# A two-layer transformer with routed experts on one core: stores of the sorted outputs begun by ScalarE, weight loads alone on SyncE, two transposes moved up, and the attention order remade

**Trace summary.** One profiled execution on the slowest core, in us unless ns is written; L12 is line 12 of the kernel. 1 busy time (PEld: TensorE's weight loads), 2 busy tenths in 40 slices (PEclk: granted clock), 3 DMA queues, 4 the chain that ended last, 5 costly groups with the idle time before them and its releaser, 6 DMA issues.

```text
span 1104.7 us, 26510 instructions
## 1 busy us (share of the span) xinstructions
PE 1016.2 (92%) x9529; PEld 484.4 (44%) x9529; DVE 872.0 (79%) x1341; ACT 763.8 (69%) x1434; POOL 531.1 (48%) x858
## 2 busy tenths in 40 slices
PE   4679899999999999999999999999989999797897
PEld 2324243434344434444444443344333333487776
DVE  7788789989899889888888889888988895152365
ACT  3137678877778886677687688887877788754421
POOL 3415352225366357645756654224473763530673
PEclk9659999999999999999999999999999998999999
DMA  4421421112211311221121121111201204256522
GB/s 120 134 66 59 138 81 37 31 31 78 78 31 54 93 59 31 59 60 31 43 75 31 51 64 35 31 31 31 60 16 37 67 21 107 62 171 191 160 71 84
DMA packets 65780, 74.84 MB, mean 68 GB/s; under 512 B 12176, under 2 KB 44176, under 8 KB 65552
## 3 DMA queue, kind: packets, MB, share of 16 engines
q1 hardware_dynamic: 61712, 66.10, 20.8%
q0 software_dynamic: 3072, 6.30, 1.9%
q10 hardware_dynamic: 864, 0.74, 0.3%
HBM read 50.55 MB, written 26.21 MB: 69 GB/s over the span
## 4 chain that ended last, share of the span: by engine, by line
PE 71%; DVE 8%; ACT 7%; issue 5%; SPq 3%; DMA 3%; POOL 2%; ACTq 1%; DVEq 0%; POOLq 0%
PE psum L773 23%; PE psum L750 14%; PE psum L718 10%; ACT probs L1044 5%; DVE block_max L1403 5%; PE psum L715 4%; PE psum L736 3%; PE psum L793 3%; PE psum L938 3%; PE psum L929 3%; PE psum L804 2%; PE psum L783 2%; PE psum L973 1%; PE psum L986 1%; DMA q_rows<-shift_t 1%
## 5 line engine op out<-in xcount | busy, mean ns | idle before, releaser
L1044 ACT ACTIVATE probs<-psum 128x512 f32<-128x512 f32 x1152 | 611.4, 604 | 181.3 <-PE psum L750 179.6
L1403 DVE TENSOR_REDUCE block_max<-psum 128x8 f32<-128x1024 f32 x576 | 673.5, 1218 | 72.7 <-PE psum L718 68.7
L750 PE MATMUL psum<-q_rows,k_rows 50*128 50x512 bf16 (+3 forms) x1536 | 325.9, 331 | 17.3 <-ACT probs L1044 8.7
L773 PE MATMUL psum<-probs,vg 128*32 128x512 f32 (+3 forms) x3072 | 326.6, 503 | 12.6 <-POOL probs L1293 7.5
L1293 POOL TENSOR_SCALAR_AFFINE_SELECT probs<-probs 128x512 f32<-128x512 f32 (+1 forms) x320 | 173.4, 550 | 223.6 <-ACT probs L1044 217.3
L718 PE MATMUL psum<-k_rows,q_rows 48*128 48x128 bf16 (+2 forms) x2560 | 264.8, 266 | 11.1 <-DVE block_max L1403 9.2
L750 PEld LDWEIGHTS psum<-q_rows,k_rows 50*128 50x128 bf16 x1536 | 105.2, 95 | 192.6 <-ACT probs L1044 151.7
L718 PEld LDWEIGHTS psum<-k_rows,q_rows 48*128 48x128 bf16 x2560 | 120.7, 96 | 137.5 <-DVE block_max L1403 54.0
L773 PEld LDWEIGHTS psum<-probs,vg 128*32 128x32 f32 x3072 | 63.2, 108 | 117.0 <-issue 75.1
L1273 POOL CAST shift<-low 128x32 bf16<-128x32 f32 x32 | 6.8, 211 | 181.5 <-DVE low L1412 181.5
L715 PE MATMUL psum<-mask 64*128 64x512 bf16 (+1 forms) x512 | 77.7, 338 | 1.2 <-DVE block_max L1403 1.0
(11 more groups left out here) (177 smaller groups left out, 943.0 us busy)
## 6 DMA issues: line engine op xcount, KB each, us to landing
k_rows<-k_split SPq DMA_DIRECT2D x378, 32.0 KB
q_rows<-q_split SPq DMA_DIRECT2D x63, 96.0 KB
out_t<-in_L_ffn_w_in SPq DMA_DIRECT2D x44, 128.0 KB
q_split<-parts SPq DMA_DIRECT2D x21, 256.0 KB
k_split<-parts SPq DMA_DIRECT2D x21, 256.0 KB
q_rows<-q_split SPq DMA_DIRECT2D x63, 64.0 KB
x_sorted<-in_L_attn_x SPq DMA_DIRECT2D x2, 1280.0 KB, 6.6
q_rows<-x_sorted SPq DMA_DIRECT2D x5, 512.0 KB, 7.1
```

The source lines that it names most:

```text
L750: done = nc.tensor.matmul(m.psum[:, bank, col:col + w], m.k_rows[rows_of(e, True), buf, pair, kb * P:(kb + 1) * P], m.q_rows[rows_of(e, Tr ...
L773: done = nc.tensor.matmul(m.psum[32 * hh:32 * hh + 32, OUT_BANK, q0 % BANK:q0 % BANK + w], m.vg[:, n % 2, kb, hh, :], m.probs[:, (n * len( ...
L1044: nc.scalar.activation(out, m.psum[rows, UNIT_AT[number % UNIT_DEPTH], 0:columns], function, **more).then_inc(bank_read, 1)
L1403: nc.vector.tensor_reduce(out, blocks, axis=AX.X, op=ALU.max).then_inc(ring_read, 1)
```

**Old kernel.**

| | us |
|---|---|
| median of 3 runs (1105.03 to 1105.91) | 1105.75 |
| the profiled execution | 1106.48 |
| its span, first to last instruction | 1104.7 |
| PE busy, of the span | 1016.2 |
| DVE busy | 872.0 |
| ACT busy | 763.8 |

**Reference program.**

```python
x = L0_attn_x                                         # (4, 1024, 128)
x = x + L0_attn(layernorm(x), W_qkv, W_out)           # causal, 16 heads of 8
x = x + L0_ffn(layernorm(x), w_freq, bias)            # a circulant product, by fft
x = x + L1_attn(layernorm(x), Wq, Wk, Wv, Wu, bu)     # causal, 16 heads of 8
x = x + L1_ffn(layernorm(x), wg1, bg1, wg2, w_in, w_out)

def L1_ffn(x, ...):                                   # E = 8 experts, HID = 256, K = 2
    g = gelu(xt @ wg1 + bg1); probs = softmax(g @ wg2)
    top_vals, top_idx = top_k(probs, 2)
    h = gelu(einsum('nd,edh->enh', xt, w_in))
    o = einsum('enh,ehd->end', h, w_out)
    return gates-weighted sum of o over the two chosen experts
```

**Change tried.**

- `store_sorted` is issued by ACT: in ACT's loop over chunks, after Gelu of c and `copy_out(c + 1)` comes the store of chunk c - 2; the stores of chunks 14 and 15 stand after the loop, ahead of the first Gelu of the last sequence. SP's loop has only weight loads (and the second part of the sorted loads).
- `copy_out(0)` follows the last `copy` of attention on ACT, and the others move one chunk later (c + 1 instead of c + 2). A one-element Gelu stands ahead of the loop.
- The turns of chunks 0 and 1 become steps of `ORDER` (`sorted_turn`), among the last steps of attention, in the banks that units use.
- Buffers 1 and 2 of `tile_in` change places, and chunk 1's loads wait for the last values instead of for the last out.
- 8 instead of 4 scatters stand ahead of the third sequence's mixing, and `LINES` is another table from its second line on.

```diff
-FIRST_SCATTERS = 4
+FIRST_SCATTERS = 8
...
-TURNS = [("chunk", 0), ("chunk", 1)]
+TURNS = []
...
-    "uruvuvruruuvcruxxOxxuruuvruuurvvxuruuvcxruuruvxxxxxuruuvuuruvuuuuvuuuxuxuruxruwxHvrxrxxvrxr",
+    "urvuvrxuruuvcruxOxuruuvruuxrxuruvuvxxuruurvcxuruuvxruuruxxxxxvuuvuuHuruvuuuuvuuuwvxvrvxcr",
...
-    return steps + mixing(1, B - 1)[:3]
+    return steps + [("sorted_turn", 0), ("sorted_turn", 1)] + mixing(1, B - 1)[:3]
...
-def store_sorted(sp, m, c):
+def store_sorted(engine, m, c):
...
             for c in range(IN_BUFFERS):
-                if c < 2:
-
-                    sp.wait_ge(ring_filled, past(RING_NUMBER["out", GROUPS_ALL - 2 + c] + 1))
+                if c == 0:
+
+                    sp.wait_ge(ring_filled, past(RING_NUMBER["out", GROUPS_ALL - 2] + 1))
+                elif c == 1:
+                    sp.wait_ge(values_done, past(NB * GROUPS_ALL))
                 else:
-                    sp.wait_ge(values_done, past(NB * GROUPS_ALL))
+                    sp.wait_ge(ring_filled, past(RING_NUMBER["out", GROUPS_ALL - 1] + 1))
                 load_in(c)
...
-                if c > 0:
-                    store_sorted(sp, m, c - 1)
...
-            store_sorted(sp, m, CHUNKS - 1)
...
+                elif kind == "sorted_turn":
+                    c = item[1]
+                    pe.wait_ge(m.sorted_loaded[0], 16)
+                    bank = unit_bank(item)
+                    for t in range(CHUNK):
+                        done = nc.tensor.transpose(m.psum[:, bank, t * P:(t + 1) * P],
+                                                   m.sorted[0][:, (c * CHUNK + t) * P:(c * CHUNK + t + 1) * P], ident)
+                    done.then_inc(bank_filled, 1)
...
+                    if (n, half) == (GROUPS_ALL - 1, 1):
+                        copy_out(0)
...
-            act.wait_ge(values_done, past(NB * GROUPS_ALL))
-            copy_out(0)
-            copy_out(1)
+
+            nc.scalar.activation(m.gate_g[0:1, 1, 0:1], m.gate_g[0:1, 1, 0:1], ACT.Gelu)
...
-                if c + 2 < CHUNKS:
-                    copy_out(c + 2)
+                if c + 1 < CHUNKS:
+                    copy_out(c + 1)
+                if c > 1:
+                    store_sorted(act, m, c - 2)
+            store_sorted(act, m, CHUNKS - 2)
+            store_sorted(act, m, CHUNKS - 1)
...
+                elif kind == "sorted_turn":
+                    number = UNIT_AT_ORDER[item]
+                    dve.wait_ge(bank_filled, past(number + 1))
+                    nc.vector.tensor_copy(m.sorted_t[:, item[1], :], m.psum[:, UNIT_AT[number % UNIT_DEPTH], :]).then_inc(bank_read, 1)
...
-            move_turn(0)
-            move_turn(1)
```

More of the change, by code:

```diff
@@ new lines @@
+    "uruvuvxruruuvcxruuurvuOuruuvvruuuvcruruuvruruuvruuruvuruuuvHururuuvruuuwr",
+    "uruvuvruruuvcruuurvuOuruuvvruuxruvcruxruvruruuvuruuxxuuuHvuurvuuuruvxuruuwr",
+    "uuruuruuuruvruuurvuruvcxuruuvOxuruxruuvvruuruvcxxruruuvuruurvuuHuvruruuvuwr",
+    "uuvruuruvuvruruuvcruuurvuOuruuvvruuuvcruruuvruruuvruuxxuuuvuuHruvuuuwvrrvvx",
+    "uuruvcuruuruOuuruvrurxuuvurvuruuxvcrxruuvruuxxruvruruuvruuxruruvuHuuxrurxuvuruw",
+    "uvruvuruuruvcruuxOxuruuvruurxxuruvuvruurxxruuvcruuruvuruxxHuuvxxruruuvuruuvrxuruuwv",
@@ new lines @@
+    "uruuvrxuuruvurxuurvcxruuvOuruxruvuvruuruvcuruuvruuxxuuuvuHuruvuuuvruruuvuwr",
+    "uuvruvxuruuvcruuruOuuruvrxuruuvvuruuvcxrxruuvruuuvruruuvruuxruvHxuuurruuuruwvr",
+    "uuruvvuruuvcruruuvOuruuvvruuuvcruruuvruuruvuruuruvuruuxxuuuHvuuruvuuwrvvxrvc",
+    "uuruOuururuuvruuruvurxuuvruuruvcurxuxrvuruuvruurxxuvruruuxruvuHururuvuruxruw",
+    "uvruvurxuuruvcruuxOxuruuvruurxxuruvuvruurxxruuvcruuruvuruxxHuuvxxruruuvuruuvrxuruuwv",
+    "uruuvrxuuruvurxuurvcxruuvOuruxruvuvruuruvcuruuvruuxxuuuvuHuruvuuuvruruuvuwr",
@@ L177 @@
+    "uuuOuruuruvxuruuruuruuruvxuvruuruvcxuruuvrxuruuvuruuvrxuruuvururuuuwvHvrxrvvcr",
+    "uuuOuururxuuruvruxruuvruvuruuvcruuruvruuvruruuuvruxxuHuuvruruuuruvurxuw",
+    "uvruvuruuruvcuruuruvOuxruuvvruuuvcxruruuvxruuruvurxuuvruruuuvruuruuuHvrurxuvvr",
+    "uuuruuvcrxxuuruvuuuOuuvuxvruruuvcuruuxvruruuvuxrxruuvruurxruuuvxuuvHxuuxxxu",
+    "uuvuvxxxuuxxxxvcuuuvuuOuuuvvuuvcuuuvuuuvuuuuvuuuuvuuuuvuuuvvvcxOxxxx",
 )
@@ L249 @@
 RING_NUMBER = {item: number for number, item in enumerate(RING)}
-IN_UNIT_BANKS = ("unit", "turn", "turn_att", "project", "gate", "logits", "ranks")
+IN_UNIT_BANKS = ("unit", "turn", "turn_att", "project", "gate", "logits", "ranks", "sorted_turn")
 UNIT_AT_ORDER = {item: number for number, item in enumerate(x for x in ORDER if x[0] in IN_UNIT_BANKS)}
@@ L947, in turn_bank @@
                     if kind == "chunk":
[L948 removed]
+                        pe.wait_ge(m.turn_moved, n - 1)
                     else:
@@ L1058, in _, with copy_out @@
             nc.scalar.activation(m.w[:, Q0:V0 + 1, :].rearrange("p a b -> p (a b)"), m.psum[:, OUT_BANK, 0:3 * P], ACT.Copy).then_inc(m.used, 1)
+            def copy_out(c):
+                k = CHUNK_SET[c]
+                act.wait_ge(m.tiles_known, k + 1)
+                if c > 2:
+                    act.wait_ge(m.out_made, c - 2)
+                for t in range(CHUNK):
+                    at = CHUNK_IN_SET[c] * CHUNK + t
+                    e = act.value_load(m.sets[k].tile_expert[:, at:at + 1], min_val=0, max_val=E - 1)
+                    nc.scalar.activation(m.tile_out[:, c % 3, t, :],
+                                         m.w_out[:, bass.DynSlice(e, 1), :, :].rearrange("p a j d -> p (a j d)"),
+                                         ACT.Copy).then_inc(m.tile_out_made, 1)
             flat = m.probs[:, :, :].rearrange("p n c -> p (n c)")
@@ L1156, in gelu @@
                                          ACT.Gelu).then_inc(gelu_done, 1)
-            def copy_out(c):
-                k = CHUNK_SET[c]
-                act.wait_ge(m.tiles_known, k + 1)
-                if c > 2:
-                    act.wait_ge(m.out_made, c - 2)
-                for t in range(CHUNK):
-                    at = CHUNK_IN_SET[c] * CHUNK + t
-                    e = act.value_load(m.sets[k].tile_expert[:, at:at + 1], min_val=0, max_val=E - 1)
-                    nc.scalar.activation(m.tile_out[:, c % 3, t, :],
-                                         m.w_out[:, bass.DynSlice(e, 1), :, :].rearrange("p a j d -> p (a j d)"),
-                                         ACT.Copy).then_inc(m.tile_out_made, 1)
             def late_step(n):
```

68 lines of the change are left out of this document (24 added, 44 removed).

**Predicted.** PE's own work was taken to bound attention, SP's issuing the chunks at 5.15 us each. Terms -6.3 - 1.8 + 1.65 - 6.8 + 1.0 = -12.25 gave 1093.5 us against the median 1105.75; range 1087 to 1103.

**Effect.** Run time went down by 1.6%.

The changed kernel takes 1087.56 us, the median of 3 runs (1086.91 to 1087.75), against 1105.75: 18.2 us or 1.65% less, a ratio of 0.9836 with a 95% interval of 0.9813 to 0.9858. That is inside the range of 1087 to 1103, 0.56 us from its lower edge, and 0.44 us outside the 1088 to 1098 of the likeliest case: 5.9 us faster than the 1093.5 forecast. The profiled execution has a span of 1086.0 us against 1104.7, 18.7 less, and it is on this pair of traces that the difference is followed.

What follows compares the result with a forecast made beforehand.

Steps and rivals of the forecast that it cites:

- the likeliest case: Whole kernel: the forecast of 1093.5 us holds, own range 1088 to 1098 us, chance 0.60.
- Stores away from SP: Sorted chunks: eleven stores at 0.57 us each leave SP's queue, chunk 15 loads 6.3 us earlier; bounds 4.7 and 11.1.
- The rival that denser transfers land later: Sorted chunks: DMA engines, not SP's issuing, set the pace; a chunk stays at 5.15 us, total 1099.8; around 1100: chance 0.17.
- a term near 0: Sorted chunks: by the skill's word "small", moving the stores' issuing would win near 0 and the sum be -5.95 us.
- Loads of chunk 1 earlier: Start of the chunks: SP begins these loads after the last values, 1.8 us earlier, inherited by chunk 15; bounds 0 and 1.8.
- The handover: Chunks to last sequence: two stores on ACT ahead of the first Gelu make PE wait, +1.65 us; bounds 1.4 and 2.0.
- The stall of group 2: Attention: the late shift transfer's 3.73 us wait and 3.1 us lost at half clock behind it both go, -6.8 us.
- a new wait of 1.0: Attention, group 2's units: DVE's normalisation delays the shift, +1.0 us, too short for the clock to fall; bounds 0 and 6.8.
- Elsewhere in attention: Remaining attention: the new order changes neither work nor lines, no reason for a sign; 0, with 4 us either way.
- The slower rival: Attention: the new order makes the shift late in eight groups; at 2.0 us each the time is 1109.5; chance 0.09.
- the case that I gave 0.08: Attention: the new order shortens other waits too, total under 1087 us; chance 0.08.

Runs made afterwards that it cites:

- run 1: Kernel before with only the new order table and eight scatters ahead, chunk stage unchanged: 1090.41 us, ratio 0.9874.
- run 3: Kernel before with one letter of its table moved, putting the shift of group 2 ahead of the late loads: 1097.26 us, ratio 0.9932.
- Run 4: Kernel before with 30 places of its table changed so that a score goes ahead of the third unit in a row: 1109.13 us, ratio 1.0042.
- 8: Kernel before with the new order up to the shift of group 12, then what is left in the old order: 1105.4 us, ratio 1.0013.
- 9: Kernel before with group 2's shift moved up, old order until the shift of group 12, then the new order: 1108.8 us, ratio 1.004.
- run 7: Changed kernel with all stores back on SP, order, first turns and buffers kept: 1093.15 us, ratio 0.9888.
- run 2: Changed kernel with the old order table and four scatters ahead, chunk stage kept as changed: 1102.28 us, ratio 0.9969.
- run 10: Kernel before with only the stores moved to ACT, old order, buffers and load waits kept: 1104.71 us, ratio 1.0006.
- run 12: The changed kernel measured once more, nothing altered: 1087.85 us, ratio 0.9852.
- 6: Changed kernel with the three second sorted loads on SP spread, one behind every second chunk's weight loads: 1088.28 us, ratio 0.9847.

**Why the prediction was right, and where it was off.**

**Stores away from SP, -6.3.** The mechanism was right: SP's issuing was the pace, 4.75 us a chunk where 4.58 was worked out, and ACT did not become it (busy 50.55 of 92 us, and PE still waits for the loads). The size was too high. The loads of the last chunks on SP, before and now:

```profile
1030.28 3.70 SPq L623 DMA_DIRECT2D out_t<-in_L_ffn_w_in  x4
```

```profile
1004.67 8.63 SPq L623 DMA_DIRECT2D out_t<-in_L_ffn_w_in  x8
```

From chunk 1's first load to the end of chunk 15's last, SP needed 1033.98 - 954.64 = 79.34 us before and 1013.30 - 938.90 = 74.40 in the changed kernel, 4.9 less. In the five other kernels with the old stage (1, 3, 4, 8, 9) it is 77.9 to 78.2 and in run 7 80.7; in runs 2, 10 and 12 it is 74.0 to 75.5. So the eleven stores were worth 3.9 us in the mean, 2.4 to 6.6 from one pair of traces to another: the 6.3 lies at the upper end, and even my lower bound of 4.7 is above the mean.

The rival that denser transfers land later fell as the pace, but it is there in part. Hidden layer 15 begins 2.0 to 2.2 us after the end of SP's last load in the seven kernels in which SP begins the stores, and 2.6 to 4.3 us after it in the changed kernel's two traces and runs 2 and 10. That took back 0.4 us in the first pair of traces and 2.1 in run 12's. The profile names no releaser for this wait, so that it is the transfers is inferred.

The Trainium skill (DMA: Bandwidth & Descriptors, Issuing engines are not separate DMA queues) calls the saved time to begin a transfer "usually small relative to the DMA itself". The trace agrees with that: ACT issues a store in 0.37 to 0.42 us, and it lands 2.7 to 3.2 us after its issue. What fell is my reading of it, a term near 0: the stores' issuing counted against SP's 5.15 us a chunk, and not against the transfer.

**Loads of chunk 1 earlier, -1.8.** SP began them 938.90 - 936.50 = 2.40 us behind the start of the last values instead of 4.18, as forecast, but the end shows less. All three terms of the stage together gave 6.3 in the first pair of traces, where the sum had 8.1; that pair has the longest of the six old stages (84.2 to 85.7 us) and the shorter of the changed kernel's two (79.39 and 82.24). Two pairs of runs differ by the early loads, together with the first turns and ACT's copies. With the stores on SP, run 7 takes 85.29 us and run 1 84.24; with the stores on ACT, run 2 takes 80.85 and run 10 80.90. So nothing of the 1.8 arrives: SP's chain was longer by 2.7 and 1.0 us in the kernels that began earlier, and in run 2 hidden layer 15 came 0.7 us later behind it. The lower bound of 0, a pause in the chain, is what came.

**The handover, +1.65.** Right: the wait is 2.34 where I wrote some 2.4, and the stage 1.5 longer. What I did not price: in four of the five traces that have this wait (runs 2, 6, 10 and 12, not the first of the changed kernel) the eight products behind it ran in 5.2 to 5.4 us instead of 3.67. So it takes 3.2 us as a rule, twice what I gave it.

**The stall of group 2, -6.8, and a new wait of 1.0.** The first by run 3: -7.6. The new wait came in run 1, at the place and of the size forecast: 0.23 us ahead of a score for DVE's copy of the shift, and 0.80 for its transfer ahead of group 2's units:

```profile
129.71 0.39 PE L750 MATMUL psum<-q_rows,k_rows 50*128 50x512 bf16 x2 [0.80 <-DMA q_rows<-shift_t]
```

In the changed kernel PE ran there at half clock and did not have to wait (its longest wait for a shift's transfer, 0.8, is at another group). The clock is the step that failed here. I took it to stay at 1.00, and it was 0.61 and 0.54; of the eight traces with this order only run 1 has 1.00.

**Elsewhere in attention, 0 with 4 either way.** This step failed: "the order changes what follows what, but neither work nor lines; ... I see no reason for a sign". The order without the moved shift was worth 6.9 us by runs 3 and 1, 7.9 without the new wait, beyond my 4. I counted PE's busy time as work that no order can shorten. The table says otherwise: 3.1 us of it went with no product removed, and 3.4 of idle time. The late starts show where: a start that is late by less than its neighbour's record shows as busy time, and there are some 4 us fewer of these. The slower rival, shifts late in eight groups, fell: those waits are 2.2 us in all. Which of the many moved steps did it is not settled. Run 4 rules out that evenness of scores among units is enough.

The sum was off by these: 0.8 at the stall, 7.9 missed in the rest of the order, and 1.8 too much in the chunks. That is 6.9 where 5.9 is to be explained (18.2 against 12.25); the medians of before alone differ by up to 1.6 between sessions. That the time is inside the range is partly luck: the misses partly cancel, and with the chunks' full 8.1 it would have been 1085.8, below 1087. What happened is, in its mechanism, the case that I gave 0.08, an order that shortens other waits too.

**What to carry to other kernels.**

When a queue's issuing is the pace, count its instructions: moving eleven stores off it was worth about 4 us of its time, some six tenths of count times price. Follow them to where they land, though: the last hidden layer began up to 2 us later behind its loads, and the last two of those stores stood ahead of work that PE waits for, and took back 1.5 to 3.2 us. And do not take a busy engine's time as fixed when the order around it is remade: a small gap can hide in it (28 us of late starts here, 24 with the new order), and a test of the order by itself costs one run.

**What was not expected of the hardware.**

With the same order and the same waits the clock need not fall at the same places: at 124 to 132 us it is 0.61 and 0.54 in the changed kernel and 1.00 in run 1, although PE waited 0.53, 0.18 and 1.36 us just ahead in both. The two traces of the changed kernel have spans of 1086.0 and 1091.3 us; 4.4 of the 5.3 us between them lie behind attention, where the second was granted 0.96 from 938 to 1018 us and the first 0.98, and where only the second fell at the handover. Single runs of this kernel lie from 1086.9 to 1093.1 us, so edits of 1.5 us are read at their place in a trace, not in a total.
